# A heads stage computed with the features on the partitions

## The edit

A chunk is now two pairs of tiles: 4 tiles, 512 tokens, eight chunks. The turned tile keeps the features on the partitions. With two keys the softmax weights are 0.5 + 0.5 tanh(d/2) and its complement, where d is the difference of the two scores, so out = mean of the values + tanh(d/2) times half the difference of the values. VectorE forms the difference and the sum of the two rows of the turned input; TensorE makes half the differences of keys and values from the difference (ScalarE copies them with the factor 0.5), and q from the whole chunk. VectorE multiplies q plus its bias by the key difference; one product with a block matrix of ones sums over each head and spreads the sum over the head's features; ScalarE takes the tangent; VectorE multiplies by the value difference. The output is a product with the output weights to which a second product adds the mean part, by weights multiplied together ahead. Biases of k cancel, that of v goes into one row that GpSimd adds to X. ScalarE now normalises, one tile at a time.

```diff
@@ -45,6 +45,9 @@
 VONE = QKV + 2
 PER_ROW = T // CHUNK
+PAIRS = 2
+HALF = PAIRS * P
+HCHUNKS = ROW_TILES // PAIRS
 def unit_count(c):
     return CT * (c % PER_ROW + 1)
...
@@ -265,6 +268,9 @@
         xn = sb("xn", [P, 2, CT, D])
         gate = sb("gate", [P, TILES, E])
         gate_s = sb("gate_s", [P, 2, CT, E])
+        nmr = sb("nmr", [P, TILES])
+        w_mean = sb("w_mean", [P, D])
+        b_all = sb("b_all", [P, D])
         fallback = sb("fallback", [P, CT, 8])
         c1 = sb("c1", [P, 1])
         c1_half = sb("c1_half", [P, 1])
@@ -303,14 +309,11 @@
         cc = room_sb("cc", [P, 4 * R], F32R)
         with ExitStack() as shared:
             raw = shared.enter_context(nc.sbuf_tensor("raw", [P, E * QKV + PACKED["split"]], F32))
...
+        xd_s = big_a[:, 0:4 * CHUNK].rearrange("p (n k) -> p n k", n=4)
+        kv_s = big_b[:, 0:2 * CHUNK].rearrange("p (n k) -> p n k", n=2)
+        qd_s = room_sb("qd_s", [P, 2, CHUNK])
+        th_s = room_sb("th_s", [P, 2, CHUNK])
+        ho_s = room_sb("ho_s", [P, 2, CHUNK])
         room.close()
         m8 = sb("m8", [P, CT, 8])
...
@@ -500,45 +501,13 @@
                 nc.gpsimd.tensor_tensor(rw_s[:, :, 2 * E:3 * E], gate[:, :, :], high, ALU.subtract).then_inc(sem("rw_ready", s), 1)
             def heads(s):
...
+                pool.wait_ge(sem("b_all_ready"), 1)
+                for c in range(HCHUNKS):
+                    part = X_rows[:, :, PAIRS * c:PAIRS * (c + 1), :]
+                    pool.wait_ge(sem("normal_ready", s), c + 1)
+                    nc.gpsimd.tensor_tensor(part, part, b_all[:, :].unsqueeze(1).unsqueeze(1).broadcast_to([P, B, PAIRS, D]),
                                             ALU.add).then_inc(sem("x_biased", s), 1)
...
             own = Steps(pool, sem("pool_steps"))
             for s, stage in enumerate((ffn, normalise, ffn, experts, heads, experts)):
...
@@ -901,66 +868,65 @@
                          "bc": spread, "og": project_out}[kind](c, n)
             def heads(s):
...
+                def turn(c):
+                    pe.wait_ge(sem("normal_ready", s), c + 1)
+                    if c >= 1:
+                        pe.wait_ge(sem("xt_copied", s), c)
+                    for n in range(B * PAIRS):
+                        last = nc.tensor.transpose(bank(0)[:, n * P:(n + 1) * P], xn[:, c % 2, n, :], ident[:, :])
                     last.then_inc(sem("xt_done", s), 1)
...
+                def project(c):
+                    par = c % 2
+                    pe.wait_ge(sem("xd_ready", s), c + 1)
+                    if c >= 2:
+                        pe.wait_ge(sem("qd_ready", s), c - 1)
+                    for m in (1, 2):
+                        last = nc.tensor.matmul(bank(3 + par)[:, (m - 1) * HALF:m * HALF], wt["w_qkv"][:, m * D:(m + 1) * D],
+                                                xd_s[:, c % 4, 0:HALF], start=True, stop=True)
+                    last.then_inc(sem("kv_done", s), 1)
+                    nc.tensor.matmul(bank(1 + par)[:, :], wt["w_qkv"][:, 0:D], xt[:, par, :], start=True, stop=True).then_inc(sem("q_done", s), 1)
+                def head_sums(c):
+                    pe.wait_ge(sem("qd_ready", s), c + 1)
+                    if c >= 1:
+                        pe.wait_ge(sem("th_ready", s), c)
+                    nc.tensor.matmul(bank(5)[:, :], wt["heads"][:, :], qd_s[:, c % 2, :], start=True, stop=True).then_inc(sem("hsum_done", s), 1)
+                def output(c):
+                    par = c % 2
+                    pe.wait_ge(sem("ho_ready", s), c + 1)
+                    if c == 0:
+                        pe.wait_ge(sem("w_mean_ready"), 1)
+                        pe.wait_ge(sem("b_all_ready"), 1)
+                    if c >= 2:
+                        pe.wait_ge(sem("x_added", s), c - 1)
+                    for n in range(B * PAIRS):
+                        here = bank(6 + par)[:, n * D:(n + 1) * D]
+                        i = n % PAIRS
+                        nc.tensor.matmul(here, xd_s[:, c % 4, HALF + i * P:HALF + (i + 1) * P], w_mean[:, :], start=True, stop=False)
+                        last = nc.tensor.matmul(here, ho_s[:, par, n * P:(n + 1) * P], wt["w_out"][:, :], start=False, stop=True)
                     last.then_inc(sem("out_done", s), 1)
...
+                nc.tensor.matmul(bank(6)[:, 0:D], wt["w_v"][:, :], wt["w_out"][:, :], start=True, stop=True).then_inc(sem("w_mean_done"), 1)
+                nc.tensor.matmul(bank(7)[:, 0:D], wt["b_v"][:, :], wt["w_out"][:, :], start=True, stop=True).then_inc(sem("b_all_done"), 1)
+                turn(0)
+                turn(1)
+                project(0)
+                for c in range(HCHUNKS):
+                    if c + 2 < HCHUNKS:
+                        turn(c + 2)
+                    if c + 1 < HCHUNKS:
+                        project(c + 1)
+                    head_sums(c)
+                    if c >= 1:
+                        output(c - 1)
+                output(HCHUNKS - 1)
             pe.wait_ge(w_loaded, 16)
...
@@ -1222,58 +1186,57 @@
                         attention(c)
             def heads(s):
...
+                act.wait_ge(sem("w_mean_done"), 1)
+                nc.scalar.activation(w_mean[:, :], bank(6)[:, 0:D], ACT.Copy, scale=0.5).then_inc(sem("w_mean_ready"), 1)
                 norm(s)
                 act.preload_act_table(ACT.Exp)
...
+                act.wait_ge(sem("nmr_ready"), 1)
+                def normal(c):
+                    if c >= 2:
+                        act.wait_ge(sem("xt_done", s), c - 1)
+                    for m in range(B * PAIRS):
+                        n = ROW_TILES * (m // PAIRS) + PAIRS * c + m % PAIRS
+                        last = nc.scalar.activation(xn[:, c % 2, m, :], X[:, n, :], ACT.Identity, scale=rstd[:, n:n + 1], bias=nmr[:, n:n + 1])
+                    last.then_inc(sem("normal_ready", s), 1)
+                def copy_x(c):
+                    act.wait_ge(sem("xt_done", s), c + 1)
+                    if c >= 2:
+                        act.wait_ge(sem("q_done", s), c - 1)
+                    nc.scalar.activation(xt[:, c % 2, :], bank(0)[:, :], ACT.Copy).then_inc(sem("xt_copied", s), 1)
+                def copy_kv(c):
+                    act.wait_ge(sem("kv_done", s), c + 1)
+                    if c >= 2:
+                        act.wait_ge(sem("ho_ready", s), c - 1)
+                    nc.scalar.activation(kv_s[:, c % 2, :], bank(3 + c % 2)[:, :], ACT.Copy, scale=0.5).then_inc(sem("kv_copied", s), 1)
+                def tangent(c):
+                    act.wait_ge(sem("hsum_done", s), c + 1)
+                    if c >= 2:
+                        act.wait_ge(sem("ho_ready", s), c - 1)
+                    nc.scalar.activation(th_s[:, c % 2, :], bank(5)[:, :], ACT.Tanh, scale=(D // HEADS) ** -0.5).then_inc(sem("th_ready", s), 1)
+                normal(0)
+                normal(1)
+                copy_x(0)
+                normal(2)
+                copy_x(1)
+                copy_kv(0)
+                for c in range(HCHUNKS):
+                    if c + 3 < HCHUNKS:
+                        normal(c + 3)
+                    if c + 2 < HCHUNKS:
+                        copy_x(c + 2)
+                    if c + 1 < HCHUNKS:
+                        copy_kv(c + 1)
+                    tangent(c)
             setup()
             for s, stage in enumerate((ffn, recurrence, ffn, experts, heads, experts)):
...
@@ -1738,84 +1699,65 @@
                         negated(c, 0)
             def heads(s):
...
+                dve.wait_ge(sem("b_all_done"), 1)
+                v.tensor_tensor(b_all[:, :], bank(7)[:, 0:D], wt["b_out"][:, :], ALU.add).then_inc(sem("b_all_ready"), 1)
                 norm(s)
...
+                dve.wait_ge(sem("norm_ready", s), 1)
+                v.scalar_tensor_tensor(nmr[:, :], mean[:, :], -1.0, rstd[:, :], ALU.mult, ALU.mult).then_inc(sem("nmr_ready"), 1)
+                def split(c):
+                    par = c % 2
+                    dve.wait_ge(sem("xt_copied", s), c + 1)
+                    if c >= 4:
+                        dve.wait_ge(sem("out_done", s), c - 3)
+                    v.tensor_tensor(xd_s[:, c % 4, 0:HALF], xt[:, par, 0:HALF], xt[:, par, HALF:2 * HALF], ALU.subtract)
+                    v.tensor_tensor(xd_s[:, c % 4, HALF:2 * HALF], xt[:, par, 0:HALF], xt[:, par, HALF:2 * HALF], ALU.add).then_inc(sem("xd_ready", s), 1)
+                def product(c):
+                    par = c % 2
+                    dve.wait_ge(sem("kv_copied", s), c + 1)
+                    dve.wait_ge(sem("q_done", s), c + 1)
+                    if c >= 2:
+                        dve.wait_ge(sem("hsum_done", s), c - 1)
+                    v.scalar_tensor_tensor(qd_s[:, par, :].rearrange("p (b n) -> p b n", b=B), bank(1 + par)[:, :].rearrange("p (b n) -> p b n", b=B),
+                                           wt["b_q"][:, :], kv_s[:, par, 0:HALF].unsqueeze(1).broadcast_to([P, B, HALF]),
```

(154 more changed lines are left out.)

## The program it belongs to

```python
def _L1_attn_ref(x, in_proj_weight, in_proj_bias, out_w, out_b):
    ...
    T, B, D = x.shape              # here T = 2, B = 2048, D = 128
    H = NUM_HEADS                  # 16
    hd = D // H
    scaling = hd ** (-0.5)
    qkv = jnp.einsum('tbd,ed->tbe', x, in_proj_weight) + in_proj_bias
    q, k, v = jnp.split(qkv, 3, axis=-1)
    q = q * scaling
    ...
    q, k, v = (to_heads(q), to_heads(k), to_heads(v))
    scores = jnp.einsum('nqd,nkd->nqk', q, k)
    attn = jax.nn.softmax(scores, axis=-1)
    out = jnp.einsum('nqk,nkd->nqd', attn, v)
    out = out.transpose(1, 0, 2).reshape(T, B, D)
    return jnp.einsum('tbd,ed->tbe', out, out_w) + out_b
```

## The kernel as it stood

| | before |
|---|---|
| median of 3 runs | 1171.4 us |
| the profiled execution's own time | 1171.16 us |
| its span in the profile | 1169.4 us |
| PE / DVE / ACT / POOL busy | 975.0 / 803.8 / 493.0 / 381.0 us |
| heads stage, first cast to last statistics | 692.36 to 772.78 us |

### Its profile

One profiled execution on the slowest core, in us unless ns is written; L12 is line 12 of the kernel. 1 busy time (PEld: TensorE's weight loads), 2 busy tenths in 40 slices (PEclk: granted clock), 3 DMA queues, 4 the chain that ended last, 5 costly groups with the idle time before them and its releaser, 6 DMA issues.

```text
span 1169.4 us, 15705 instructions
## 1 busy us (share of the span) xinstructions
PE 975.0 (83%) x5186; PEld 763.3 (65%) x5186; DVE 803.8 (69%) x2283; ACT 493.0 (42%) x1067; POOL 381.0 (33%) x422
## 2 busy tenths in 40 slices
PE   2539764559699999899999967759999989999995
PEld 1427433337599999576676654449999957667664
DVE  4776677667688989664566248958988966456623
ACT  2437491447345555433323314424555543332330
POOL 1526631128566665100000026636666510000000
PEclk9878785769799999899999979979999999999997
DMA  6000000000000000000000000000000000000002
GB/s 222 1 0 1 1 0 1 1 0 1 1 1 2 1 1 1 1 1 1 2 1 1 1 1 1 1 1 1 1 2 1 1 1 1 1 1 1 1 1 72
DMA packets 6336, 9.58 MB, mean 8 GB/s; under 512 B 624, under 2 KB 4720, under 8 KB 6000
## 3 DMA queue, kind: packets, MB, share of 16 engines
q1 hardware_dynamic: 6256, 8.58, 2.3%
HBM read 6.48 MB, written 2.10 MB: 7 GB/s over the span
## 4 chain that ended last, share of the span: by engine, by line
PE 53%; issue 26%; DVE 14%; ACT 5%; POOL 1%; DMA 0%; DVEq 0%; ACTq 0%
PE PS L753 21%; PE PS L880 5%; PE PS L846 5%; PE PS L648 2%; PE PS L678 2%; PE PS L735 2%; PE PS L810 2%; DVE xn L1387 1%; PE PS L834 1%; PE PS L918 1%; PE PS L872 1%; PE PS L835 1%; PE PS L599 1%; DVE acc L1630 1%; PE PS L663 1%
## 5 line engine op out<-in xcount | busy, mean ns | idle before, releaser
L1157 ACT ACTIVATE prod<-PS,gate_s 128x192 f32<-128x192 f32 x384 | 140.4, 418 | 123.4 <-PE PS L753 119.0
L1630 DVE SCALAR_TENSOR_TENSOR acc<-PS,gate_s,acc 128x192 f32<-128x192 f32 x512 | 187.5, 404 | 6.7 <-PE PS L753 5.0
L753 PE MATMUL PS<-wqkv_h,xt_h 128*128 128x384 f32 x512 | 180.7, 353 | 2.8 <-ACT prod L1157 2.8
L753 PE MATMUL PS<-wqkv_h,xt_l 128*128 128x384 f32 x512 | 172.6, 337 | 0.0
L753 PE MATMUL PS<-wqkv_l,xt_h 128*128 128x384 f32 x512 | 172.4, 337 | 0.0
L1198 ACT ACTIVATE p_t<-PS 128x512 f32<-128x512 f32 (+3 forms) x160 | 84.1, 532 | 201.3 <-PE PS L837 121.3
L1699 DVE TENSOR_TENSOR mx_s<-PS,att_t 128x512 f32<-128x512 f32 x128 | 87.3, 687 | 96.3 <-PE PS L872 83.1
L880 PEld LDWEIGHTS PS<-late,mx_s 128*128 128x128 f32 x1024 | 135.1, 195 | 26.9 <-issue 20.8
L846 PE MATMUL PS<-p_t,qkv 128*65 128x512 f32 (+3 forms) x320 | 142.6, 531 | 0.0
L880 PE MATMUL PS<-late,mx_s 128*128 128x128 f32 x1024 | 139.1, 280 | 1.2 <-DVE X L1707 1.2
L1666 DVE TENSOR_REDUCE row_max<-PS 128x1 f32<-128x512 f32 (+3 forms) x160 | 94.3, 608 | 45.6 <-PE PS L810 32.0
(11 more groups left out here) (251 smaller groups left out, 1874.0 us busy)
## 6 DMA issues: line engine op xcount, KB each, us to landing
out_dram<-X SPq DMA_DIRECT2D x1, 2048.0 KB, 8.7
raw<-wqkv_dram SPq DMA_DIRECT2D x1, 1536.0 KB, 7.3
late<-late_dram SPq DMA_DIRECT2D x1, 1088.0 KB, 9.6
raw<-split_dram SPq DMA_DIRECT2D x1, 896.0 KB, 9.1
early<-early_dram SPq DMA_DIRECT2D x1, 745.5 KB, 4.1
w_gx<-w_in_dram SPq DMA_DIRECT2D x8, 1.0 KB, 4.0
w_ga<-w_a_dram SPq DMA_DIRECT2D x8, 1.0 KB, 2.1
X<-x_dram SPq DMA_DIRECT2D x2, 0.5 KB, 9.9
```

The source lines that it names most:

```text
L753: last = nc.tensor.matmul(bank(4 + g % RING)[:, 0:2 * QKV], x_part[:, par, tok], w_part[:, cols], start=(m == 0), stop=(m == 2))
L1157: nc.scalar.activation(prod[:, t % 2, 2 * m + h, :], bank(4 + g % RING)[:, h * QKV:(h + 1) * QKV], ACT.Copy, scale=gate_s[:, par, t, e:e + ...
L1630: last = v.scalar_tensor_tensor(acc[:, q, h, :], y, weight, acc[:, q, h, :], ALU.mult, ALU.add)
```

## Measured

New time over old: 0.9723, so faster.

| | before | after |
|---|---|---|
| median of the runs | 1171.45 us | 1142.15 us |
| ratio, 95% interval | | 0.9723 [0.9698, 0.9747] |
| the profiled execution's own time | 1171.16 us | 1140.05 us |
| its span in the profile | 1169.4 us | 1138.3 us |
| heads stage, first cast or sum to last statistics | 80.4 us | 48.8 us |

The ratio puts the kernel at 0.9723 x 1171.4 = 1139 us, a gain of 32 us; the two medians alone give 29 us. The spans differ by 31.1 us and the heads stage by 31.6 us, so the gain lies in this stage alone. In what follows a stage is measured from the start of the expert stage's last addition to X to the first operation of the next stage's statistics on VectorE: 690.41 to 772.81 before, 82.4 us, and 690.46 to 741.24 after, 50.8 us.

What follows compares the result with a forecast made beforehand. VectorE was taken to bound the old heads stage, TensorE the new: eight chunks of 5.9 us make 47 us, with 9 us fill and 4 us drain 60 us against 80.4, so 1151 us, range 1141 to 1161 us.

Steps and rivals of the forecast that it cites:

- VectorE sets the old pace: Old heads stage, steady part: VectorE, busy 51.0 of 56 us, sets the 4.11 us between starts of tile pairs.
- TensorE becomes the limit, nearly full, at the full clock: New heads stage: TensorE limits at 5.9 us a chunk, nearly full, clock near 0.99; VectorE needs near 4 us.
- 5.9 us a chunk: TensorE's chunk in the new heads stage: wide products worth three at 0.89 us, eight small products and four transposes at 0.27.
- 47 us of chunks, 9 us of fill, 4 us of drain, 60 us: New heads stage's total: eight chunks 47 us, estimated fill 9 us and drain 4 us, 60 us against 80.4.
- The waits between engines don't overlap: Way to slower: each heads-stage chunk runs as one 9.8 us chain, stage 92 us, kernel 1183 us; chance of slower 0.05.

## Afterwards

### Why the direction was right and the size too small

The forecast was 20 us off the heads stage and 1151 us for the kernel; the stage lost 31.6 us and the kernel took 1142 us by its median, 1139 us by the ratio.

The main cause: the new form gives VectorE under half the work for the same tokens, 14.97/4 = 3.7 us for a chunk of four tiles in place of 2 x 3.99 for two pairs, and VectorE's work paced the old stage. With about 4 us of multiplications a chunk, which nothing reads, added to VectorE in the changed kernel, the kernel took 1167.7 us, and 25.4 of the 31.6 us that the stage had won were gone. With less work for TensorE in the old form (its bias product left out) the pace stayed at 4.1 us a pair. In the new form TensorE sets the pace, 4.80 us a chunk.

- "VectorE sets the old pace": right as a pace (3.99 us busy in 4.11), but not the only limit. The chain of the kernel before goes round through VectorE, TensorE and ScalarE once in two pairs, in 8.22 us, the same 4.11 a pair. When VectorE was relieved by 0.75 us a pair in the old form (GpSimd's addition of the output bias, beside which VectorE's operations took longer, left out), this loop became shorter by 0.75 us, so the pace fell by only 0.37, to 3.74 us. With the bias product left out, the chain went round through GpSimd, ScalarE and VectorE, in 4.11 us a pair. The new form's saving at VectorE, 2.1 us a pair, would by the first loop leave 8.22 - 2.1 = 6.1 us for two pairs, against the 4.80 measured: an estimate that a lighter VectorE in the old order would not have given the whole gain. No run shows it. That the forecast didn't see these loops cost it nothing, since in the new form TensorE is always busy.
- "TensorE becomes the limit, nearly full, at the full clock": right. It is busy 19.21 of 19.21 us at a granted clock of 1.00, and with four small products a chunk left out the pace fell from 4.80 to 3.91 us, exactly their time.
- "5.9 us a chunk" for TensorE: this is the step that failed, the size of TensorE's term. It measured 4.80. The four transposes take 0.44 us, not 4 x 0.27 = 1.08; eight small products take 8 x 0.22 = 1.8, not 2.2; the wide ones 0.86, not 0.89 each. Two errors share the 1.1 us. The transposes were priced like products, and one takes half of a product's time (0.11 against 0.22 us): 0.44 us. And the prices were means of a group's busy time, 0.27 in place of 0.22 us and 0.89 in place of 0.86: about 0.7 us. The 0.27 came from short groups that each end in a tail of their own (four products in a row read 1.05 us); in a full queue the next work starts inside that tail, and only the 0.22 us between starts is left.
- "47 us of chunks, 9 us of fill, 4 us of drain, 60 us": measured from the first sum at 692.41, the first projection starts at 700.58 (fill 8.2), the last product ends at 739.57 (39.0, the slow first projection counted in) and the last statistics at 741.20 (drain 1.6), 48.8 us. So 8 of the 11 us that were missed lie in the chunks, 2.4 in the drain and 0.8 in the fill. After the last product only one addition to X (0.69 us) and its statistics (0.87 us) are left; the additions before it run beside the last products.
- "The waits between engines don't overlap", the way to slower: did not happen. In the changed kernel nothing but TensorE stands in the chain of a chunk. The new order, with operands ready ahead, is meant to allow this; no run took it away. The step's length is not the reason: with one pair a step in place of two the kernel took 1141.2 us, the same.

What the 31.6 us consist of is thus settled in its main part and not in full: 25.4 us need VectorE's smaller work; the rest, about 6 us at most, goes with TensorE's smaller work and the new order together, which were not separated. Of the 3.99 us that VectorE was busy for a pair in the old form, 0.75 went when GpSimd's addition was left out: time in which GpSimd's passes held it up. So part of "VectorE's smaller work" is that GpSimd, which had 5.81 us of work for two pairs, now has one addition of 1.27 us a chunk. How much of the gain this carries was not measured in the new form. TensorE's work fell less than its busy time says (6.46 us for two pairs before, 4.80 after): by the spacing of a full queue a pair cost it 2 x 0.82 us for projections with their biases, 0.22 for each of two turns and 0.44 for two output products, 5.0 us for two pairs. This is an estimate from the rows of the kernel before (a pair's two projections start at 736.11 and 736.93 us, for one) and from the turns and small products of the kernel after.

### What to carry to other kernels

Price a term of a sum by the spacing of records in a full queue, not by a group's mean busy time: here the mean over short groups made a small product 23% too dear (0.27 us in place of 0.22), and pricing a transpose like a product made it cost twice what it does. When one engine paces a stage, look for the loop behind it before crediting a lighter engine with all its savings: relieved by 0.75 us a pair, the old order gave 0.37 back. Putting features on the partitions turned sums over small groups and their weights into wide passes and one product, and with TensorE's queue full the step's length made no difference here (1141.2 against 1142.2 us).

### What the runs showed of the hardware

A GpSimd pass over buffers can hold up a VectorE operation on two buffers until it ends: a sum of 32 elements a partition took 0.71 us beside GpSimd's addition and 0.18 us without it, and a subtraction of 128 columns 0.66 us beside a GpSimd pass and 0.29 without. The time counts as busy time of VectorE. It also goes the other way: in the kernel before, a product of VectorE keeps its 0.41 us, and GpSimd's product that started with it takes 0.92 us, where it took 0.63 us in the run in which it did not meet that VectorE product.

```profile
736.93 0.92 POOL L527 TENSOR_TENSOR hp<-hq,hw 128x256 f32<-128x256 f32 x1 [1.13 <-DVE hw L1780]
...
736.95 0.41 DVE L1788 TENSOR_TENSOR hp<-hq,hw 128x256 f32<-128x256 f32 x1
```

The operation with one operand in the accumulation banks, the addition to X, did not stretch: 0.41 us beside GpSimd's product, 0.42 us at the end of the stage with GpSimd idle. The Trainium skill bears on this in "SBUF — State Buffer", "Who interferes with whom": a VectorE instruction with two inputs in the buffer memory contends with a GpSimd instruction that reads it, for ports that one of them locks at a time, and one with at most one such input, outside the two-port modes, does not contend. The trace agrees, by these numbers.

A transpose of 128 x 128 in f32 takes 0.11 us when four follow each other on TensorE at the full clock, half of the 0.22 us of a product of that size.
